# One block instead of four: a gated cross-attention and expert layer on a hand-drawn memory plan, with its first loads in pieces

## The chip, the cores and the metric

The kernel runs on one core of a Trainium2 chip. The metric is the device time of one execution in microseconds (us), less is better. A core has five engines with instruction queues of their own: TensorE (PE), VectorE (DVE), ScalarE (ACT), GpSimd (POOL) and SyncE (SP), which here issues nearly all loads. Engines wait for one another by semaphores. Operands lie in SBUF (128 partitions), matmul results in the eight banks of PSUM.

## The reference, cut to what matters

```python
# x, ctx: (4, 1024, 512) f32; 16 heads of 32; 8 experts 512 -> 2048 -> 512
q = layernorm(x) @ W_q ; k, v = split(ctx @ W_kv)
attn = softmax((q k^T + position_bias) * sqrt(32))      # per batch and head, 1024 x 1024
x = x + tanh(g_xattn) * ((attn v) @ W_proj)
z = layernorm(x)
e = argmax(mean over tokens of z @ Wr + br)             # one expert per batch
x = x + tanh(g_ffn) * (relu(z @ W1[e] + b1[e]) @ W2[e] + b2[e])
```

All is f32. The kernel gets near f32 from the faster fp32r matmuls by splitting each operand into a high half (rounded to fp32r) and a low half (the rest) and adding three products (high x high, high x low, low x high).

## The kernel before

Four functions run one after another, each with semaphores, SBUF and PSUM of its own and one `nc.Block()`. At the end of a block all engines meet before the next block's first instruction. A loop over n is written by `repeat`: pass 0, a hardware loop over passes 1 to n - 2, pass n - 1. A tile t is 512 tokens: two per batch (u = 0, 1), eight in all.

**project_qkv** (lines 152 to 411). SP loads the key half of Wkv (L199), the context cin (L208), the value half (L211), x (L213) and Wq (L216), 1 MB each. DVE splits the key weights (L298 high, L300 low), rounds the context (c_hi, L306) and subtracts half of c_lo (L336), POOL the other half (L237), then DVE splits the value weights, takes the statistics of x and z (L311 to L323), splits Wq. PE waits for all of the key weights' and the context's halves and then computes, tile by tile, four key products (48 matmuls, L370), four value products with the transposes of z between them (L396), four query products. ACT takes the high half of each result (L253), DVE the low half (L329), and ACT stores both (L258) to q_scr, k_scr and v_scr in device memory.

**attention** (lines 414 to 686). For each of 16 heads there are 32 tiles of 128 queries (8 per batch). SP loads q_pack, k_pack (L486, L490), v (L494) and the bias (L499). Per tile PE computes scores (two matmuls, L627), DVE adds the bias and finds the row's bound (L566), ACT takes the exponent and row sum (L602), POOL inverts the sum (L547) and scales (L551), PE transposes (eight, L646) four tiles later (LAG), DVE and ACT copy one half each to probsT (L476, L584), and PE multiplies with v (L658) in pairs of key blocks, 13 tiles later (PV0). At the end of a group ACT copies the result (L589) and stores it by four DMAs (L594). PE's order in a tile is scores, outputs, transposes, written out by hand; after the last head a tail of 13 steps holds the last transposes and outputs. Then SP has Wproj and the first two y tiles loaded (L533, L692) and DVE splits Wproj (L575, L577).

**project_out** (lines 696 to 933). ACT rounds y (y_hi, L806); DVE subtracts the first y_lo (L838), POOL the others (L776). PE makes four products a tile (L894, 48 matmuls) and the transposes of z2 (L901) of the tile before. DVE adds the gated result to x (x1, L849) and takes statistics (L853 to L864), POOL makes z2 (L785 to L793), ACT copies its transposes with their sums (L826) and stores x1 and z2T (L819, L830). After the last tile the router runs: DVE sums (L871), 32 small matmuls (L930), the best expert of each batch (L875 to L884).

**expert_ffn** (lines 936 to 1146). SP reads the batch's expert (L978) and loads its weights in 16 chunks of two 256 KB DMAs into four slots (L984, L986). DVE splits each chunk (L1069, L1071). PE computes the next hidden chunk (`hidden`, 12 matmuls, L1114) and then this chunk's part of the result (`result`, 12 matmuls, L1126). ACT makes the relu twice (L1048, L1051), DVE the low half (L1083). POOL adds the gated b2 to x1 (L1024), DVE the result (L1096), ACT stores the tile (L1036).

```python
def repeat(eng, n, body):
    body(0)
    with eng.Fori(1, n - 1) as i:
        body(i)
    body(n - 1)
```

## Time and profile before

| what | value |
| --- | --- |
| time, median of 3 runs | 2158.36 us (2154.7 to 2159.28) |
| the profiled execution | 2158.69 us |
| its span, first to last instruction | 2156.9 us |
| mean granted clock of TensorE | 0.987 of full |
| memory traffic | 342 MB, mean 159 GB/s |

The profile is one execution recorded on the chip. Busy times are per engine; "idle before" is how long an engine stood still ahead of an instruction, and the name behind the arrow is the work that released it. PEld is the loading of weights into PE, beside its matmuls. PEclk is the clock granted to PE as a share of full speed. A matmul's own duration is modelled and overlaps the next, so starts are read.

### The profile page before, as it was taken

The page shows a single profiled execution, that of the slowest core. Times are in us where ns is not written, and L with a number is a line of the kernel's source. Part 1 is how long each engine was busy: PE and PEld are TensorE (multiplying, and loading weights), DVE is VectorE, ACT ScalarE, POOL GpSimd, SP SyncE. Part 2 cuts the span into 40 slices and gives each one's busy share as a digit, 9 for nine tenths or more (in the row PEclk, how much of TensorE's full clock was granted, in tenths as well). Part 3 has the DMA queues.
Part 4 walks back from the last instruction along what each step waited for, and adds up shares of the span by engine and source line. Part 5 has one row for each costly group of instructions (what it writes and reads, how often), then busy time and mean ns, then how long its engine had stood idle before and what let it go on. Part 6 is the DMA issues. An engine that isn't in the chain of part 4 may idle for free. (4 is left out here: it accounts for less than half of the span.)

```text
span 2156.9 us, 42587 instructions
## 1 busy us (share of the span) xinstructions
PE 2079.2 (96%) x14112; PEld 1608.2 (75%) x14112; DVE 1494.4 (69%) x2299; ACT 1179.2 (55%) x2067; POOL 917.9 (43%) x892
## 2 busy tenths in 40 slices
PE   7999979999999999999999998969999999999998
PEld 5888856767777777777777776858888887888887
DVE  6344439999999999999999995445555654556554
ACT  1222239888888898888889883322222222222222
POOL 1121117777777777777777774631101100011010
PEclk9999989999999999999999999979999999999999
DMA  6664477444655654555466433963434434344341
GB/s 242 245 213 179 173 235 197 137 129 137 170 148 159 173 158 117 142 156 162 142 175 169 132 116 126 316 253 122 155 101 157 143 117 147 109 145 158 99 133 55
DMA packets 163204, 342.02 MB, mean 159 GB/s; under 512 B 19250, under 2 KB 52018, under 8 KB 161074
## 3 DMA queue, kind: packets, MB, share of 16 engines
q1 hardware_dynamic: 115570, 265.39, 40.9%
q10 hardware_dynamic: 47552, 75.52, 9.6%
q8 instruction: 53, 0.87, 0.2%
q14 instruction: 29, 0.24, 0.0%
HBM read 265.34 MB, written 75.50 MB: 158 GB/s over the span
## 5 line engine op out<-in xcount | busy, mean ns | idle before, releaser
L566 DVE CUSTOM_DVE_ANT_0 xs<-scores_ps,bias_sb 128x1024 f32<-128x1024 f32 x512 | 624.3, 1220 | 79.6 <-PE scores_ps L627 79.6
L602 ACT ACTIVATE xs<-xs,exp_bias 128x1024 f32<-128x1024 f32 x512 | 589.1, 1151 | 122.8 <-DVE exp_bias L566 117.5
L551 POOL TENSOR_SCALAR xs<-xs,inv_sum 128x1024 f32<-128x1024 f32 x512 | 569.3, 1126 | 41.4 <-POOL inv_sum L547 38.3
L646 PEld LDWEIGHTS pT_ps<-ident,xs 128*128 128x128 f32 x4096 | 460.3, 141 | 159.6 <-POOL xs L551 87.3
L646 PE MATMUL pT_ps<-ident,xs 128*128 128x128 f32 x4096 | 548.1, 277 | 16.6 <-ACT probsT L584 15.0
L627 PE MATMUL scores_ps<-k_pack,q_pack 128*128 128x512 f32 x1024 | 367.7, 441 | 13.2 <-DMA k_pack<-k_scr 12.3
L1048 ACT ACTIVATE h_full<-h_ps,b_sb 128x512 f32<-128x512 f32 x128 | 88.1, 689 | 530.1 <-PE h_ps L1114 530.1
L476 DVE COPY probsT<-pT_ps 128x512 f32<-128x512 f32 x512 | 351.4, 686 | 16.9 <-PE pT_ps L646 16.7
L1114 PE MATMUL h_ps<-zT,w_hi 128*128 128x512 f32 x1024 | 318.9, 393 | 12.0 <-DVE w_lo L1071 9.5
L1083 DVE TENSOR_TENSOR h_lo<-h_full,h_hi 128x512 fp32r<-128x512 f32 x128 | 95.8, 748 | 301.4 <-ACT h_hi L1051 301.3
L584 ACT ACTIVATE probsT<-pT_ps 128x512 f32<-128x512 f32 x512 | 296.3, 579 | 3.0 <-PE pT_ps L646 3.0
L658 PE MATMUL y_ps<-probsT,v_sb 128*32 128x256 f32 x4096 | 273.5, 385 | 0.6 <-ACT y_stage L589 0.6
L547 POOL TENSOR_TENSOR inv_sum<-row_sum,minus_one 128x2 f32<-128x2 f32 x256 | 178.0, 695 | 219.4 <-ACT xs L602 219.1
L1114 PEld LDWEIGHTS h_ps<-zT,w_hi 128*128 128x128 f32 x1024 | 193.9, 190 | 53.4 <-issue 11.6
L1024 POOL TENSOR_TENSOR x<-x,b_gated 128x512 f32<-128x512 f32 x32 | 51.9, 1651 | 405.8 <-DMA x<-x_scr 405.8
L658 PEld LDWEIGHTS y_ps<-probsT,v_sb 128*32 128x32 f32 x4096 | 107.9, 109 | 136.4 <-issue 92.5
L1114 PE MATMUL h_ps<-zT,w_lo 128*128 128x512 f32 x512 | 200.9, 392 | 0.0
L1126 PE MATMUL y_ps<-w_hi,h_hi 128*128 128x512 f32 x512 | 199.5, 390 | 0.0
L1126 PE MATMUL y_ps<-w_lo,h_hi 128*128 128x512 f32 x512 | 199.5, 390 | 0.0
L1126 PE MATMUL y_ps<-w_hi,h_lo 128*128 128x512 f32 x512 | 199.5, 390 | 0.0
L627 PEld LDWEIGHTS scores_ps<-k_pack,q_pack 128*128 128x128 f32 x1024 | 156.5, 193 | 15.9 <-DMA k_pack<-k_scr 12.7
L1071 DVE TENSOR_TENSOR w_lo<-w_raw,w_hi 128x1024 fp32r<-128x1024 f32 x128 | 164.6, 1286 | 4.4
(93 smaller groups left out, 2189.7 us busy)
## 6 DMA issues: line engine op xcount, KB each, us to landing
bias_sb<-bias SPq DMA_DIRECT2D x128, 512.0 KB, 5.7
q_pack<-q_scr SPq DMA_DIRECT2D x128, 256.0 KB, 4.8
k_pack<-k_scr SPq DMA_DIRECT2D x128, 256.0 KB, 5.3
w_raw<-W1c SPq DMA_DIRECT2D x128, 256.0 KB, 2.7
w_raw<-W SPq DMA_DIRECT2D x128, 256.0 KB, 2.9
k_scr<-qk_out ACTq DMA_DIRECT2D x32, 512.0 KB, 3.5
q_scr<-qk_out ACTq DMA_DIRECT2D x32, 512.0 KB, 7.6
cin<-ctxT SPq DMA_DIRECT2D x8, 1024.0 KB, 5.1
```

Of the source, the lines that this page charges most:

```text
L476: copy(probsT[:, b % 2, half * 4:half * 4 + 4, qt * P:(qt + 1) * P], pT_ps[:, pT_bank(jt, half), :].rearrange("p (k q) -> p k q", q=P)).th ...
L547: pool.tensor_tensor(inv_sum[:, i:i + 2], row_sum[:, i:i + 2], minus_one[:, :], ALU.pow).then_inc(inverted, 1)
L551: pool.tensor_scalar(xs[:, k, :], xs[:, k, :], inv_sum[:, k:k + 1], 0.0, ALU.mult, ALU.add).then_inc(normalised, 1)
L566: dve.tensor_tensor_reduce(out=xs[:, j % NX, :], in0=scores_ps[:, j % 2, :], in1=bias_sb[:, qt, :], scale=-INV_SCALE, scalar=3.4e38, op0=A ...
L584: return act.activation(out, in_, ACT.Copy)
L602: act.activation(xs[:, i, :], xs[:, i, :], ACT.Exp, bias=exp_bias[:, i:i + 1], scale=-1.0, accum_out=row_sum[:, i:i + 1]).then_inc(exp_rea ...
L627: last = pe.matmul(scores_ps[:, j % 2, half * TB:(half + 1) * TB], q_pack[:, b, qt * P:(qt + 1) * P], k_pack[:, b, half * TB:(half + 1) * TB],
L646: last = pe.transpose(pT_ps[:, pT_bank(j, half), k * P:(k + 1) * P], xs[:, j % NX, kt * P:(kt + 1) * P], ident[:, :])
L658: last = pe.matmul(y_ps[DH * q:DH * q + DH, 0:QW], v_sb[:, b, kt, :], probsT[:, b % 2, kt, q * QW:(q + 1) * QW], start=(kt == 0), stop=(kt ...
L1071: dve.tensor_tensor(w_lo[:, slot, :, :], w_raw[:, slot, :, :], raw(w_hi[:, slot, :, :]), ALU.subtract).then_inc(w_lo_ready, 1)
L1114: last = pe.matmul(h_ps[:, f % 2, :], w[:, f % NW, 0, cs], zT[:, u, l, ct, :], start=(ct == 0 and i == 0), stop=(ct == CT - 1 and i == 2))
L1126: last = pe.matmul(y_ps[:, j, :], a[:, f % 2, js], w[:, f % NW, 1, :], start=(f == 0 and i == 0), stop=(f == NF - 1 and i == 2))
```

## The change

There is one block for everything. All SBUF tensors lie at offsets written by hand, so that a stage's tensors lie over dead ones of the stage before, and PSUM is one tensor of eight banks whose use is assigned by number. No two stages are separated by a meeting of all engines; their order on each queue, and semaphores, hold them apart.

At the start the key weights and tile 0's context come in four pieces each, alternating, then the value weights in four; DVE splits each weight piece and subtracts the context's low half, ACT rounds the context, the value weights and Wq; PE makes tile 0's four key products together, piece by piece. In tile 0 the transposes of z stand before and behind the last value product.

Between the query products of the last tile stand the scores of attention's tiles 0 to 3, with their bias and exponents; the heads' loop begins at tile 4. q_pack and k_pack are one tensor. The first packs, biases and v are loaded while the tiles of later batches are still projected. In the last head ACT (high) and POOL (low) split Wproj in quarters (at tiles 2, 10, 18, 26 and 6, 14, 22, 30), and ACT and DVE split the first y tile in quarters in the last four tiles. The tail of attention on PE is interleaved with the four products of the projection's tile 0.

The projection's tiles are unrolled. The router runs per batch: batch b's expert is chosen in tile 2b + 3, the last one's inside the first expert tile. The first expert's z and four weight chunks are loaded, and z and two chunks split, ahead of the projection's last tile; PE begins the experts' first two hidden chunks before the last tile's z2 transposes. b2 has a load of its own, later. The last tile of the result is stored in four pieces.

The diff, cut to its core:

```diff
+    def at(self, name, kb, shape, dt=F32):
+        return self.nc.alloc_sbuf_tensor_at(name, shape, dt, offset=SBUF0 + kb * KB)
...
-        ident = top.enter_context(nc.sbuf_tensor("ident", [P, P], F32))
-        experts = top.enter_context(nc.sbuf_tensor("experts", [1, B, 8], U32))
-        project_qkv(nc, x, ctxT, Wq, Wkv, q_scr, k_scr, v_scr, ident)
-        proj = ProjectionInputs(nc, top, CT, HB, T)
-        attention(nc, bias, Wproj, q_scr, k_scr, v_scr, y_scr, ident, proj, B, T, S, H, DH, INV_SCALE)
-        ffn = FfnInputs(nc, top, CT, HB)
-        project_out(nc, x, g_xattn, Wr, br, y_scr, x1_scr, z2_scr, ident, experts, proj, ffn)
-        expert_ffn(nc, g_ffn, W1c, b1c, W2, b2, x1_scr, z2_scr, experts, out, ffn, B, T)
...
+        wkv_raw, wq_raw = at("wkv_raw", 0, [P, CT, 2 * D]), at("wq_raw", 32, [P, CT, D])
+        qk_out = at("qk_out", 16, [P, 4, 2, TB], F32R)
+        z = at("z", 56, [P, TT, D])
+        xin, cin = at("xin", 64, [P, HB, TT, D]), at("cin", 80, [P, HB, CT, TB])
+        wkv_hi, wkv_lo = at("wkv_hi", 96, [P, CT, 2 * D], F32R), at("wkv_lo", 112, [P, CT, 2 * D], F32R)
+        c_hi, c_lo = at("c_hi", 128, [P, CT, TB], F32R), at("c_lo", 136, [P, CT, TB], F32R)
+        z_hi, z_lo = at("z_hi", 144, [P, CT, TB], F32R), at("z_lo", 152, [P, CT, TB], F32R)
...
+        pack = at("pack", 0, [P, B, 2, T], F32R)
+        bias_sb = at("bias_sb", 32, [P, NQ, S])
+        xs = at("xs", 64, [P, NX, S])
+        probsT = at("probsT", 96, [P, 2, NKT, T])
...
+        block = top.enter_context(nc.Block())
+        def scores_bank(j):
+            return bank[:, 2 * (j % 2):2 * (j % 2) + 2, :].rearrange("p a n -> p (a n)")
+        def pT_bank(j, half):
+            return 4 + (2 * j + half) % 3
+        Y_BANK, Z2T_BANK, H_BANK = 7, 4, 6
+        ROUTE_BANK = (7, 7, 7, 4)
...
+            Wk = Wkv.rearrange("(c p) n -> p c n", p=P)
+            for ct in range(CT):
+                sp.dma_start(wkv_raw[:, ct, 0:D], Wk[:, ct, 0:D]).then_inc(wk_loaded[ct], 16)
+                sp.dma_start(cin[:, 0, ct, :], ctxT[0, ct * P:(ct + 1) * P, 0:TB]).then_inc(c_first[ct], 16)
+            for ct in range(CT):
+                sp.dma_start(wkv_raw[:, ct, D:2 * D], Wk[:, ct, D:2 * D]).then_inc(wv_loaded[ct], 16)
...
+            def first_head():
+                sp.wait_ge(wk_lo_ready, CT)
+                sp.wait_ge(wv_lo_ready, CT)
+                sp.wait_ge(wq_lo_ready, 1)
+                for i in range(4):
+                    sp.wait_ge(qk_stored[i], 16 * 2 * HB)
+                load_pack(0, 0)
+                for qt in range(6):
+                    load_bias(0, qt)
+                sp.wait_ge(v_stored, 16)
+                load_v(0, 0)
+                for i in range(4):
+                    sp.wait_ge(qk_stored[i], 16 * 2 * HB * 2)
+                load_pack(0, 1)
+                sp.wait_ge(v_stored, 32)
+                load_v(0, 1)
+                sp.wait_ge(zT_ready, CT * NT)
+                load_bias(0, 6)
+                load_bias(0, 7)
+                for i in range(4):
+                    sp.wait_ge(qk_stored[i], 16 * 2 * NT)
+                sp.wait_ge(v_stored, 16 * B)
+                for b in (2, 3):
+                    load_pack(0, b)
+                    load_v(0, b)
+                sp.dma_start(wp_raw[:, :, :], Wproj.rearrange("(c p) n -> p c n", p=P)).then_inc(wp_loaded, 16)
...
+            load_y(0, 0, 0)
+            load_y(1, 0, 1)
+            load_x(0, 0, 0)
+            load_x(1, 0, 1)
+            for t in range(2, NT - 1):
+                load_y(t, t // HB, t % HB)
+                load_x(t, t // HB, t % HB)
+            load_y(NT - 1, B - 1, HB - 1)
...
+            sp.wait_ge(expert_ready, 1)
+            first_expert = expert_of(0)
+            sp.wait_ge(z_stored[0], 16)
+            load_z(0)
+            for f in range(NW):
+                load_w(first_expert, 0, f)
+            load_b1(first_expert, 0)
+            load_x(NT - 1, B - 1, HB - 1)
...
+                    if is_last(h, H) and j % 8 == 6:
+                        ct = j // 8
+                        pool.wait_ge(wp_hi_ready, ct + 1)
+                        pool.tensor_tensor(wp_lo[:, ct, :], wp_raw[:, ct, :], raw(wp_hi[:, ct, :]), ALU.subtract
+                                           ).then_inc(wp_lo_ready, 1)
...
+            for ct in range(CT):
+                act.wait_ge(c_first[ct], 16)
+                copy(c_hi[:, ct, :], cin[:, 0, ct, :]).then_inc(c_hi_first, 1)
+            for ct in range(CT):
+                act.wait_ge(wv_loaded[ct], 16)
+                copy(wkv_hi[:, ct, D:2 * D], wkv_raw[:, ct, D:2 * D]).then_inc(wv_hi_ready, 1)
...
+                    if is_last(b, B) and u == HB - 1:
+                        exponent(0, 0)
+                        exponent(1, 1)
+                        take_hi(t, 2 * CT, CT)
+                        take_hi(t, 2 * CT + 1, CT + 1)
+                        store(q_scr, t, b, u, 0, CT)
+                        store(q_scr, t, b, u, 1, CT + 1)
+                        exponent(2, 2)
+                        take_hi(t, 2 * CT + 2, CT + 2)
+                        store(q_scr, t, b, u, 2, CT + 2)
+                        exponent(3, 3)
+                        take_hi(t, 2 * CT + 3, CT + 3)
+                        store(q_scr, t, b, u, 3, CT + 3)
...
+                    if is_last(h, H):
+                        if j % 8 == 2:
+                            ct = j // 8
+                            if ct == 0:
+                                act.wait_ge(wp_loaded, 16)
+                            copy(wp_hi[:, ct, :], wp_raw[:, ct, :]).then_inc(wp_hi_ready, 1)
+                        if j >= TILES - CT:
+                            ct = j - (TILES - CT)
+                            if ct == 0:
+                                act.wait_ge(y_loaded[0], 32)
+                            copy(y_hl[:, 0, 0, ct, :], y[:, 0, ct, :]).then_inc(y_hi_first, 1)
...
+                if t == NT - 3:
+                    split_hi(0, 0)
...
+            for j in range(TT):
+                act.wait_ge(res_ready, TT * (NT - 1) + j + 1)
+                act.dma_start(out[(NT - 1) * TB + j * P:(NT - 1) * TB + (j + 1) * P, :], x1[:, HB - 1, j, :]
+                              ).then_inc(out_stored[HB - 1], 16)
...
+            for ct in range(CT):
+                dve.wait_ge(wk_loaded[ct], 16)
+                dve.tensor_copy(wkv_hi[:, ct, 0:D], wkv_raw[:, ct, 0:D]).then_inc(wk_hi_ready, 1)
+                dve.wait_ge(wk_hi_ready, ct + 1)
+                dve.tensor_tensor(wkv_lo[:, ct, 0:D], wkv_raw[:, ct, 0:D], raw(wkv_hi[:, ct, 0:D]), ALU.subtract
+                                  ).then_inc(wk_lo_ready, 1)
+                dve.wait_ge(c_hi_first, ct + 1)
+                dve.tensor_tensor(c_lo[:, ct, :], cin[:, 0, ct, :], raw(c_hi[:, ct, :]), ALU.subtract
+                                  ).then_inc(c_lo_first, 1)
...
+                        dve.wait_ge(c_lo_ready, NT - 1)
+                        add_bias(0, 0)
+                        add_bias(0, 1)
+                        take_lo(t, 2 * CT, CT)
+                        take_lo(t, 2 * CT + 1, CT + 1)
+                        add_bias(0, 2)
+                        take_lo(t, 2 * CT + 2, CT + 2)
+                        add_bias(0, 3)
+                        take_lo(t, 2 * CT + 3, CT + 3)
...
+                if t == NT - 2:
+                    split_z(0, 0)
+                    split_chunk(0, 0, 1)
+                    split_chunk(1, 1, 1)
...
+            def first_keys():
+                for ct in range(CT):
+                    pe.wait_ge(wk_lo_ready, ct + 1)
+                    pe.wait_ge(c_lo_first, ct + 1)
+                    for i in range(CT):
+                        for n, (a, m) in enumerate(((0, 0), (0, 1), (1, 0))):
+                            last = pe.matmul(bank[:, 4 + i, :], w_kv[a][:, ct, i * P:(i + 1) * P], cs[m][:, ct, :],
+                                             start=(ct == 0 and n == 0), stop=(ct == CT - 1 and n == 2))
+                        if ct == CT - 1:
+                            last.then_inc(out_ready, 1)
...
+                    seam = is_last(b, B) and u == HB - 1
+                    if seam:
+                        scores(0, 0, 0)
+                        scores(1, 1, 0)
+                    for ot in range(CT):
+                        if seam and ot >= 2:
+                            scores(ot, ot, 0)
...
+                    if isinstance(h, int) and n == LAG:
+                        pe.wait_ge(dve_out, 2 * CT * NT)
...
+            tail_transposes(0)
+            tail_transposes(1)
+            for j in range(4):
+                outputs_at(H, j)
+            project(0, 0)
+            tail_transposes(2)
+            tail_transposes(3)
+            outputs_at(H, 4)
+            project(0, 1)
+            for j in range(5, PV0):
+                outputs_at(H, j)
+            project(0, 2)
+            project(0, 3)
...
+            for t in range(NT - 1):
+                pe.wait_ge(y_lo_ready, t + 1)
+                for j in range(TT - 1):
+                    project(t + 1, j)
+                if t and t % 2 == 0:
+                    router(t // 2 - 1)
+                z2_transposes(t, 0)
+                z2_transposes(t, 1)
+                project(t + 1, TT - 1)
+                z2_transposes(t, 2)
+                z2_transposes(t, 3)
...
+            pe.wait_ge(route_ready, B - 1)
+            hidden(0, 0, 0)
...
+                        if begin and f == 0:
+                            z2_transposes(NT - 1, 0)
+                            z2_transposes(NT - 1, 1)
+                        if begin and f == 3:
+                            router(B - 1)
                         result(t, f)
+                        if begin and f == 0:
+                            z2_transposes(NT - 1, 2)
+                            z2_transposes(NT - 1, 3)
...
```

## Rows read from the trace of the kernel before

**Rows 1.** The page's first part: busy time, share of the span, instructions.

```profile
PE 2079.2 (96%) x14112; PEld 1608.2 (75%) x14112; DVE 1494.4 (69%) x2299; ACT 1179.2 (55%) x2067; POOL 917.9 (43%) x892
```

**Rows 2.** What PE waited for: us in total, times, longest us.

```profile
PE pT_ps L646 <- ACT probsT L584: 15.0, 17, 1.0
PE out_ps L370 <- POOL c_lo L237: 14.1, 1, 14.1
PE scores_ps L627 <- DMA k_pack<-k_scr: 12.3, 1, 12.3
PE h_ps L1114 <- DVE w_lo L1071: 9.5, 2, 8.6
...
PE zT_ps L901 <- POOL z L793: 7.0, 2, 6.6
PE h_ps L1114 <- issue: 2.5, 1, 2.5
```

**Rows 3.** The timeline of the start: start us, us, engine, line, operation.

```profile
5.82 1.23 DVE L298 CAST wkv_hi<-wkv_raw 128x2048 fp32r<-128x2048 f32 x1 [5.82 <-DMA wkv_raw<-Wkv]
7.08 2.29 DVE L300 TENSOR_TENSOR wkv_lo<-wkv_raw,wkv_hi 128x2048 fp32r<-128x2048 f32 x1
...
14.11 0.77 PE L370 MATMUL out_ps<-c_hi,wkv_hi 128*128 128x512 f32 x1 [14.11 <-POOL c_lo L237]
...
41.24 1.23 DVE L306 CAST c_hi<-cin 128x2048 fp32r<-128x2048 f32 x1 [6.94 <-PE out_ps L370]
```

**Rows 4.** A stretch's busy times, granted clock (PEclk), DMA share, GB/s.

```profile
1446.73:1451.00 4.27, 4.27 (x10) 3.44 (x11) 1.23 (x2) 0.00 (x0) 1.04 (x1) 0.50 1.04 377
```

**Rows 5.** The chain that ended last, experts: start us, us, matmuls.

```profile
1446.73 8.13 PE h_ps L1114 x24
1454.86 2.72 PE y_ps L1126 x12
...
1802.80 4.58 PE h_ps L1114 x12
```

**Rows 6.** DMA throughput of the first 16 us, in 40 slices.

```profile
GB/s 0 0 0 0 77 20 123 374 404 410 410 410 399 374 410 399 410 410 410 405 410 410 410 410 410 399 394 369 410 410 384 410 405 404 410 410 410 410 410 410
```

**Rows 7.** DMA issues by size: KB each, median us from issue to landing.

```profile
w_raw<-W1c SPq DMA_DIRECT2D x128, 256.0 KB, 2.7
```

**Rows 8.** Groups of instructions: busy us, mean ns, idle before.

```profile
L253 ACT ACTIVATE qk_out<-out_ps 128x512 fp32r<-128x512 f32 x64 | 38.3, 598 | 153.1 <-PE out_ps L370 79.9 <-DVE qk_out L329 35.9 <-DMA q_scr<-qk_out 35.8
L237 POOL TENSOR_TENSOR c_lo<-cin,c_hi 128x2048 fp32r<-128x2048 f32 (+1 forms) x8 | 35.6, 4452 | 202.7 <-DVE c_hi L306 202.7
```

**Rows 9.** The timeline from the queries into attention.

```profile
298.24 0.57 SPq L486 DMA_DIRECT2D q_pack<-q_scr  x1
...
305.49 2.07 PE L627 MATMUL scores_ps<-k_pack,q_pack 128*128 128x512 f32 x4 [12.29 <-DMA k_pack<-k_scr]
...
319.91 1.22 DVE L566 CUSTOM_DVE_ANT_0 xs<-scores_ps,bias_sb 128x1024 f32<-128x1024 f32 x1
...
321.65 1.22 DVE L566 CUSTOM_DVE_ANT_0 xs<-scores_ps,bias_sb 128x1024 f32<-128x1024 f32 x1
...
331.56 1.07 PE L658 MATMUL y_ps<-probsT,v_sb 128*32 128x256 f32 x16
```

**Rows 10.** Scores alone in a stretch of one head: PE busy, PEld, clock, DMA.

```profile
1225.44:1286.77 61.33, 22.79 (x64) 9.68 (x64) 1.00 0.42 131
```

**Rows 11.** The timeline from the last scores to the projection.

```profile
1299.97 0.71 PE L627 MATMUL scores_ps<-k_pack,q_pack 128*128 128x512 f32 x2
...
1320.79 0.77 PE L894 MATMUL y_ps<-wp_hi,y_hi 128*128 128x512 f32 x1 [7.03 <-DVE y_lo L838]
```

**Rows 12.** Busy times of ten microseconds of the projection (columns as rows 4).

```profile
1380.00:1390.00 10.00, 10.00 (x53) 8.29 (x52) 4.85 (x12) 2.53 (x8) 6.16 (x5) 1.00 0.76 263
```

**Rows 13.** The timeline at the projection's last matmul.

```profile
1424.34 0.39 PE L894 MATMUL y_ps<-wp_hi,y_lo 128*128 128x512 f32 x1
```

**Rows 14.** The timeline of the end: the last instruction.

```profile
2152.29 0.38 ACTq L1036 DMA_DIRECT2D out<-x  x1
```

More of the change, by code:

```diff
@@ L24 @@
 EPS = 1e-5
+SBUF0 = 16512
+KB = 1024
+SMALL = 206 * KB
 def wait_count(eng, sem, n):
@@ new lines, in gated_block @@
+        wp_hi, wp_lo = at("wp_hi", 172, [P, CT, D], F32R), at("wp_lo", 180, [P, CT, D], F32R)
+        y = at("y", 188, [P, HB, CT, TB])
+        wr_sb, br_sb = small("wr_sb", [P, CT, NE]), small("br_sb", [1, NE])
+        gates = small("gates", [P, 4])
+        gate, gate_t, gate4, gate_t4 = (gates[:, i:i + 1] for i in range(4))
+        shift = small("shift", [P, TT])
+        z_sum, z_tot = small("z_sum", [P, CT, B, HB]), small("z_tot", [P, CT, B])
+        route, best = small("route", [1, B, NE]), small("best", [1, B, 8])
@@ new lines, in head_loads @@
+            def head_loads(h):
+                if isinstance(h, int) and h == 0:
+                    first_head()
+                    return
+                load_pack(h, 0)
+                load_pack(h, 1)
+                load_v(h, 0)
+                load_pack(h, 2)
+                load_bias(h, 0)
+                load_bias(h, 1)
+                load_v(h, 1)
+                for qt in range(2, NQ):
+                    load_bias(h, qt)
+                load_pack(h, 3)
+                load_v(h, 2)
+                load_v(h, 3)
@@ L220, in _ @@
+            repeat(sp, B, expert_loads)
         @block.gpsimd
@@ new lines, in store_result, with expert @@
+            def store_result(t, u):
+                act.wait_ge(res_ready, TT * (t + 1))
+                act.dma_start(out[bass.ds(t * TB, TB), :].rearrange("(j p) n -> p j n", p=P), x1[:, u, :, :]
+                              ).then_inc(out_stored[u], 16)
+            store_x1(NT - 1)
+            act.wait_ge(z_stored[1], 16 * (B - 1))
+            def expert(b):
+                for u in range(HB):
+                    t = HB * b + u
+                    begin = isinstance(t, int) and t == 0
+                    for f in range(NF):
+                        hidden(NF * t + f, b, f)
+                        if begin and f == 1:
+                            for ct in range(CT):
+                                take_z2(NT - 1, ct)
+                            store_z2(NT - 1)
+                        if f == 2 and not begin:
+                            store_result(t - 1, (u + 1) % HB)
+                        if f == NF // 2 and not (is_last(b, B) and u == HB - 1):
+                            wait_count(act, chunk_done, NF * t)
+                            split_hi(t + 1, (u + 1) % HB)
@@ L626, in scores @@
                 for half in range(2):
-                    last = pe.matmul(scores_ps[:, j % 2, half * TB:(half + 1) * TB],
-                                     q_pack[:, b, qt * P:(qt + 1) * P], k_pack[:, b, half * TB:(half + 1) * TB],
-                                     start=True, stop=True)
+                    last = pe.matmul(bank[:, 2 * (j % 2) + half, :], pack[:, b, 0, qt * P:(qt + 1) * P],
+                                     pack[:, b, 1, half * TB:(half + 1) * TB], start=True, stop=True)
@@ new lines, in heads, with project @@
+                    transposes(n - LAG, (j - LAG) % TILES)
+            repeat(pe, H, heads)
+            def project(t, j):
+                u = t % HB
+                if t:
+                    pe.wait_ge(x1_ready, TT * (t - 1) + j + 1)
+                else:
+                    pe.wait_ge(biased, ALL - 1 + j // 2)
+                for ct in range(CT):
+                    if t == 0 and j == 0:
+                        pe.wait_ge(y_lo_first, ct + 1)
+                        pe.wait_ge(wp_lo_ready, ct + 1)
+                    for n, (a, w) in enumerate(((0, wp_hi), (0, wp_lo), (1, wp_hi))):
+                        last = pe.matmul(bank[:, j, :], y_hl[:, u, a, ct, j * P:(j + 1) * P], w[:, ct, :],
@@ new lines, in router, with hidden @@
+                last.then_inc(route_done, 1)
+            for t in range(NT - 1):
+                pe.wait_ge(y_lo_ready, t + 1)
+                for j in range(TT - 1):
+                    project(t + 1, j)
+                if t and t % 2 == 0:
+                    router(t // 2 - 1)
[4 more added lines that the diff above has]
+                z2_transposes(t, 3)
+            def hidden(t, u, f):
```

1285 lines of the change are left out of this document (565 added, 720 removed).

## The prediction

> **What bounds the kernel now.** I read the page's engine shares first: TensorE (PE) is busy 2079.2 us of a span of 2156.9, so at most 77.7 us can come from filling its idle time [rows 1]. The list of what PE waited for, with the rows of the one wait that is left out of it, says where they lie [rows 2, 11]: 14.1 before its first matmul, 12.3 before the first scores, 7.0 before the output projection, 6.6 (of the 7.0 on the POOL row) and 8.6 (of the 9.5 on the w_lo row) around the router and the first expert. The reader is to see that each long wait occurs once, at the start or at a block's border. Only the 15.0 on ACT is spread: 17 waits of at most 1.0, about one a head. The stages themselves are PE work without gaps, and the change leaves their loops as they are.
>
> An idle stretch costs twice. After it PE runs at the lower of its two levels, 1.2 GHz: for 4.27 us the granted clock is 0.50, with ten matmuls, 0.427 us each [rows 4], where twelve in a row take 2.72 at 2.4 GHz, 0.227 each [rows 5]. The border in front of the experts took 8.13 for 24 matmuls in place of 5.44. Even 2.5 us of idleness was enough: behind the one wait on "issue" twelve matmuls took 4.58 [rows 2, 5].
>
> **The start (pieces).** Now DVE splits 1 MB of key weights, ACT does nothing, and PE begins at 14.11, behind POOL's part of the context split; tile 0's values end at 41.2 (when DVE's next c_hi is let go), its queries 48 matmuls later, at 52.1 [rows 3]. In the change eight pieces of 256 KB alternate, weights and context. Data flows at 410 GB/s from about 2.7 us on [rows 6], so a piece is 0.64 us: the first weights are there at 3.9, the first context at 4.6, the last of the eight at 8.4 (a 256 KB load later on lands 2.7 after issue [rows 7], so nothing is much sooner). DVE per piece: a quarter of 1.23, and of 2.29 twice (weights' low, context's low) [rows 3], 1.6 with its waits; ACT's copy of the context is 0.60 [rows 8]. PE begins at 6.0. Its 48 key matmuls (ten slow) end at 18.8 and are never behind DVE's 1.6 a piece. Three value products follow to 27.0. x, queued behind the twelve pieces, lands at 14; its statistics stand behind four low halves on DVE, and with some 6 us for the chain to z (an estimate) z is there at 26.4, in time. The transposes' second half now comes after the last value product, with ACT and DVE behind it: PE idles 1.5 to 34.8. Queries end at 45.7. DVE prepares tile 1 as long as now, and delays its first key by about 0.4. **Gain 6.0**; bounds 3 (pieces share the bandwidth and all come late; z late) to 8 (the whole shift of PE's start).
>
> **Border 1, queries to attention.** Before: PE idles 12.3 before the scores at 305.49, so its queries end at 293.2 [rows 2, 9]. Then the fill: up to the first output matmuls at 331.56 PE issues 14 pairs of scores and 9 groups of transposes. A steady tile costs 61.33/32 = 1.917 [rows 10], its outputs 0.53 of it (1.07 per two tiles [rows 9]), so scores with transposes are 1.4 (0.5 and 0.9). 11.5 x 1.4 = 16.1 of work in 26.1: 10.0 more lost. Sum 22.3. After: pack, bias and v are loaded by SP in tiles 5 to 7 (SP's order: behind the last x load, whose wait is for tile 5's z); four tiles' scores stand between the last query products. What is late next: behind the last product ACT still has exponent(3), which waits for DVE's bias of tile 3, then the high half, then DVE the low half, and PE waits for that low half before tile 4's scores, since pT shares its banks: 2.8 us idle. After 2.5 of it the clock fell [rows 5], so I add 1.5 for a slow stretch. Then tiles 4 to 13 go at DVE's pace of 1.74 (two starts of its bias in succession [rows 9]) against PE's 1.4: 3.4. Sum 7.7. Packs 2 and 3 wait for the last query stores, but have until tile 16, 24 us later. **Gain 14.6**; bounds 9 (the fill at half clock as long as now) to 20 (2.3 lost).
>
> **Border 2, attention to projection.** Before: from the last scores at 1299.97 to the fourth product's end, 1320.79 + 4.27 + 38 x 0.227 = 1333.7 [rows 11, 4, 5], 33.7 us. After, the work in it is 0.5 of scores, 5 groups of transposes at 0.9, seven pairs of outputs at 1.07, 48 matmuls at 0.227: 23.4. Added waits: the last copies of ACT and DVE stand behind the first half's y_hi and y_lo (0.60 and 0.57 each, four of each): 1.1. And the last head now carries Wproj's split: four ACT copies of 0.60 and four POOL subtractions of 1.1 (a quarter of 4.45 [rows 8]). ACT is busy in nine tenths of a tile, and one more small copy on it per head already gives the waits of up to 1.0, so these eight hit covers of some tenths: 0.4 each, 3.0. 27.5. **Gain 6.2**; bounds 1 (each inserted operation at full length) to 11 (all hidden).
>
> **Border 3, router and experts.** Before: from the last projection matmul (1424.34 + 0.23 [rows 13]) to the end of the second hidden chunk (1446.73 + 8.13 [rows 5]) 30.3 us. The work: six groups of four transposes at 0.45, 24 matmuls, 5.44, the router 0.3: 8.4. After: batch 0's expert is known in tile 3, so SP loads z and four weight chunks (3 MB) during tiles 4 to 6, ahead of the last x; DVE splits z and two chunks (2.29 + 2 x 1.76 = 5.8 by size [rows 3]) inside tile 6, whose PE work is 48 matmuls and four groups, 12.7; of ten projection microseconds DVE is busy in 4.85 [rows 12], so 6.2 of its own. That fits, but tile 7's x1 is late, so z2 of tile 7 is ready only after the second hidden chunk: 2.0 of stalls. **Gain 19.9**; bounds 14 (the loads come late through the full DMA, or DVE and POOL hold each other up) to 22.
>
> **End.** The last store is a quarter: now 4.6 us from its issue at 2152.29 to the end of the span [rows 14], a 256 KB transfer 2.7 [rows 7]. **Gain 1.7**, 0.5 to 2.5.
>
> **At nothing:** the router's pieces (DVE has the time in each tile), gates and tables (ACT, before its last copies), the unrolled projection, and b2 (POOL needs it a full tile later). The loop over experts keeps its one stop on "issue", 2.5 idle and 1.9 slow. The trace shows such a stop once in all loops: the fourteen middle passes of the heads jump back thirteen times without one [rows 2], and by that the sum has nothing for jumps. The Trainium skill, "Runtime: NRT & Kernel Launch", Instruction fetch mechanics, says that a taken branch outside the fetched pages must first fetch its target; by it each jump back could cost, now or after, and that is the fourth rival below.
>
> **Sum.** 6.0 + 14.6 + 6.2 + 19.9 + 1.7 = 48.4. The profiled execution took 2158.7 (0.3 over the median shown, 2158.36), so **2110.3 us**. Bounds: 27.5 to 63.5, that is 2095.2 to 2131.2.
>
> **Rivals.**
> *The seams leak* (0.16): borders 1 and 2 at their lower bounds, 9 and 1: 2110.3 + 5.6 + 5.2 = 2121.1. For: ACT nearly full in the last head; a slow clock that lasted through the old fill. Against: POOL and DVE have room.
> *It doesn't interleave at border 1* (0.05): SP takes its queue in order, and if pack 0 is asked for only at the end of the queries, PE waits the 7.3 us from the pack's issue at 298.24 to the scores [rows 9], as now: 4.5 more than my 2.8, and 2 of slow clock: 2116.8. Against: its waits are for batch 0's stores, long done.
> *The seams close* (0.15): everything at the upper bounds, 2095.2. For: PE has other work at every border. Against: the 2.8 and 3.4 follow from orders written down.
> *Jumps begin to cost, slower* (0.04): with one program per engine for all stages, the heads' loop (13 jumps back) and the queries' loop (1) stop PE as the experts' loop does, 2.5 + 1.9 = 4.4 each: 14 x 4.4 = 61.6 lost against 48.4 won, 2110.3 + 61.6 = 2171.9. It decides from 11 such stops on. For: the one stop on "issue". Against: the same body jumps freely now. The Trainium skill's rule, cited above, speaks for it too; by the rows the heads' jumps are free.
>
> **Numbers.** Forecast 0.60, its own range 2101 to 2119. The overall range of 2096 to 2127 takes in the leaking seams and half of the closing ones, and leaves out the jumps. A measurement of this kernel can tell about 0.2%, 4.3 us: faster by more 0.94, within 0.02 (some ten to twelve jumps stopping), slower 0.04.
>
> **What would show it.** PE's waits: no single one over 3.5 us but the first, about 6.0; an idle spot of 2 to 3 before the fifth scores; low half of wq done before the queries; head-long windows unchanged at 64 score matmuls in 61.3; small waits on ACT or POOL in the last head, 3 in sum; the first expert matmul within 2 us of the last transposes of tile 6; granted clock 1.00 at borders 2 and 3. The forecast is wrong if steady tiles take longer than 1.92, if PE waits on "issue" in loops, or if z or weights of expert 0 are what the first expert matmul waits for.

## The result, and the profile after

The changed kernel takes **2130.9 us** (median of 4 runs, 2126.2 to 2132.4) against 2157.6 of the kernel before (4 runs, 2154.7 to 2159.3) on the same chip: ratio 0.9874, 95% interval 0.9855 to 0.9893. It is faster by 26.7 us where the prediction said 48.4, and 2130.9 lies above the range of 2096 to 2127. The profiled execution took 2131.5 (span 2129.7). Busy shares after, beside [rows 1]:

```profile
PE 2075.4 (97%) x14112; PEld 1605.0 (75%) x14112; DVE 1491.6 (70%) x2312; ACT 1188.3 (56%) x2083; POOL 929.3 (44%) x894
```

What PE waited for after, beside [rows 2] (us in total, times, longest us):

```profile
PE bank L1049 <- ACT probsT L513: 15.7, 18, 1.0
PE bank L1014 <- DVE z_lo L814: 8.5, 1, 8.5
PE bank L1126 <- POOL z L486: 8.1, 2, 5.1
PE bank L990 <- DVE c_lo L795: 6.6, 1, 6.6
PE bank L1049 <- DVE probsT L844: 3.1, 3, 1.9
PE bank L1163 <- issue: 3.0, 1, 3.0
PE bank L979 <- DVE qk_out L774: 2.4, 1, 2.4
PE bank L967 <- issue: 1.7, 1, 1.7
```

The waits on DMA, y_lo, c_lo and w_lo that the change was to remove are gone or halved. Two long ones are not as forecast: 8.5 us on z_lo, in the middle of a stage in which the old kernel waited 0.7 for it, and 5.1 us on POOL's z, with 3.0 before it. Laid beside each other by the starts of what PE does, the two traces give (us; a plus is time won; tile 7's queries are taken to begin with the scores that stand before them in the changed kernel):

| Stretch on PE | before | after | won | forecast |
|---|---|---|---|---|
| tile 0's queries begin | 40.96 | 34.84 | +6.1 | 6.0 |
| from there to tile 7's queries | 241.2 | 253.2 | **-12.0** | 0 |
| tile 7's queries to the first outputs | 49.4 | 33.0 | +16.4 | 14.6 |
| first outputs to the last scores | 968.4 | 968.1 | +0.3 | 0 |
| last scores to the end of tile 0's four products | 34.3 | 29.9 | +4.4 | 6.2 |
| from there to the experts' third hidden chunk | 123.2 | 111.6 | **+11.5** | 19.9 |
| the experts from there to the last matmul | 693.7 | 695.2 | -1.5 | 0 |
| last matmul to the end of the span | 5.8 | 3.8 | +2.0 | 1.7 |

The expectations below say 253.4 and 16.6 for 253.2 and 16.4; the reading of these marks had been 0.2 us off.

**The loss inside the queries.** The timeline between 182 and 207 us, SP's and ACT's rows and PE's wait:

```profile
182.08 0.37 SPq L254 DMA_DIRECT2D xin<-x  x1
182.69 0.57 ACTq L531 DMA_DIRECT2D q_scr<-qk_out  x1
182.69 0.57 SPq L265 DMA_DIRECT2D pack<-q_scr  x1
...
185.29 3.47 SPq L278 DMA_DIRECT2D bias_sb<-bias  x6
...
192.80 1.27 SPq L273 DMA_DIRECT2D v_sb<-v_scr  x1
193.92 0.60 ACT L513 ACTIVATE qk_out<-bank 128x512 fp32r<-128x512 f32 x1 [8.92 <-DMA q_scr<-qk_out]
...
206.85 2.37 PE L1014 MATMUL bank<-ident,z 128*128 128x128 f32 x8 [8.47 <-DVE z_lo L814]
```

SP was held up to here by the last x load. Then no wait stood before pack 0, six biases, v, pack 1 and v: 5.3 MB went out in 11 us, beside tile 4's four q stores. Those stores are what ACT waits for before it writes its four slots again, for tile 5's keys. In the run "one tile later" below, where no wait held them up, ACT wrote the first slot 4.0 us after its store was issued (216.29 and 220.24) and the others 2.7 us apart; here it waited from 185.0 to 193.9. Busy times of that stretch, all engines (after the lengths: PE, PEld, DVE, ACT, POOL, then granted clock, DMA share, GB/s):

```profile
194.00:200.00 6.00, 4.38 (x24) 3.33 (x22) 1.38 (x2) 1.12 (x2) 0.00 (x0) 1.00 1.04 416
200.00:206.00 6.00, 0.00 (x0) 0.00 (x0) 1.38 (x2) 1.72 (x3) 0.00 (x0) 0.74 1.05 403
206.00:212.00 6.00, 5.01 (x15) 3.95 (x16) 2.77 (x4) 2.35 (x5) 0.00 (x0) 0.50 1.03 357
212.00:218.00 6.00, 6.00 (x26) 4.92 (x25) 0.00 (x0) 1.20 (x2) 0.00 (x0) 0.91 0.17 65
```

DMA is full up to 212, PE stands for 8.5 us, and the granted clock is 0.50 (the lower level) from 206 to 212: 15 matmuls, against 26 in the six microseconds from 212 on.

**The router's border.** z2, POOL's four tensor_scalar, for tiles 5, 6 and 7 (timeline, POOL; DVE's split beside it):

```profile
1387.08 3.05 POOL L486 TENSOR_SCALAR z<-x,rstd,shift 128x512 f32<-128x512 f32 x4 [0.17 <-POOL shift L479]
...
1399.41 2.29 DVE L867 TENSOR_TENSOR zT_u<-z_in,zT_u 128x2048 fp32r<-128x2048 f32 x1 [1.44 <-ACT zT_u L513]
1399.73 7.84 POOL L486 TENSOR_SCALAR z<-x,rstd,shift 128x512 f32<-128x512 f32 x4 [0.17 <-POOL shift L479]
1402.34 1.59 DVE L876 TENSOR_TENSOR w_lo<-w_raw,w_hi 128x1024 fp32r<-128x1024 f32 x1
...
1407.62 1.90 PE L1126 MATMUL bank<-ident,z 128*128 128x128 f32 x8 [2.97 <-POOL z L486]
...
1417.54 7.02 POOL L486 TENSOR_SCALAR z<-x,rstd,shift 128x512 f32<-128x512 f32 x4 [0.17 <-POOL shift L479]
...
1424.61 1.82 PE L1126 MATMUL bank<-ident,z 128*128 128x128 f32 x8 [5.15 <-POOL z L486]
```

The same four instructions take 3.05 us for tile 5 and 7.84 and 7.02 for tiles 6 and 7, where DVE splits z and weights beside them, and PE waits for both. The granted clock was 0.61 from 1408 to 1412 and 0.60 from 1424 to 1428.

### The profile page after: what moved, and what is told of

Same layout as the page of the kernel before. It is cut to its first block, busy times and chain, and to the rows that moved or that the text cites. A ratio compares the mean times of both kernels' runs of the same rounds, so it can differ in the third digit from the quotient of the medians.

```text
span 2129.7 us, 42445 instructions
## 1 busy us (share of the span) xinstructions
PE 2075.4 (97%) x14112; PEld 1605.0 (75%) x14112; DVE 1491.6 (70%) x2312; ACT 1188.3 (56%) x2083; POOL 929.3 (44%) x894
## 4 chain that ended last, share of the span: by engine, by line
PE 91%; issue 3%; DVE 2%; ACT 2%; DMA 1%; POOL 1%; ACTq 0%; DVEq 0%; SPq 0%; POOLq 0%
PE bank L1049 22%; PE bank L1163 16%; PE bank L1178 16%; PE bank L1060 12%; PE bank L979 11%; PE bank L967 9%; PE bank L1099 4%; DMA q_scr<-qk_out 1%; ACT xs L547 1%; PE bank L1126 1%; ACT probsT L513 1%; POOL z L486 1%; PE bank L1014 1%; PE bank L990 1%; DVE xs L784 0%
## 5 line engine op out<-in xcount | busy, mean ns | idle before, releaser
L784 DVE CUSTOM_DVE_ANT_0 xs<-bank,bias_sb 128x1024 f32<-128x1024 f32 x512 | 624.2, 1219 | 72.4 <-PE bank L979 72.4
L1049 PEld LDWEIGHTS bank<-ident,xs 128*128 128x128 f32 x4096 | 457.8, 141 | 164.1 <-POOL xs L454 84.8
L1049 PE MATMUL bank<-ident,xs 128*128 128x128 f32 x4096 | 546.1, 276 | 20.1 <-ACT probsT L513 15.7
L979 PE MATMUL bank<-pack 128*128 128x512 f32 x1024 | 363.8, 436 | 2.4 <-DVE qk_out L774 2.4
L844 DVE COPY probsT<-bank 128x512 f32<-128x512 f32 x512 | 351.3, 686 | 20.5 <-PE bank L1049 20.4
L1163 PE MATMUL bank<-zT_u,w_hi 128*128 128x512 f32 x1024 | 317.3, 391 | 3.2 <-issue 3.0
L513 ACT ACTIVATE probsT<-bank 128x512 f32<-128x512 f32 x512 | 297.2, 580 | 9.3 <-PE bank L1049 9.3
L1060 PE MATMUL bank<-probsT,v_sb 128*32 128x256 f32 x4096 | 274.2, 386 | 0.0
L1178 PE MATMUL bank<-w_hi,h_hi 128*128 128x512 f32 x512 | 200.2, 391 | 0.0
L1163 PE MATMUL bank<-zT_u,w_lo 128*128 128x512 f32 x512 | 200.2, 391 | 0.0
```

The lines of the kernel that those rows point to most:

```text
L513: return act.activation(out, in_, ACT.Copy)
L784: dve.tensor_tensor_reduce(out=xs[:, j % NX, :], in0=scores_bank(j), in1=bias_sb[:, qt, :], scale=-INV_SCALE, scalar=3.4e38, op0=ALU.add, ...
L844: dve.tensor_copy(probsT[:, b % 2, 0:4, qt * P:(qt + 1) * P], bank[:, pT_bank(jt, 0), :].rearrange("p (k q) -> p k q", q=P)).then_inc(dve_ ...
L979: last = pe.matmul(bank[:, 2 * (j % 2) + half, :], pack[:, b, 0, qt * P:(qt + 1) * P], pack[:, b, 1, half * TB:(half + 1) * TB], start=Tru ...
L1049: last = pe.transpose(bank[:, pT_bank(j, half), k * P:(k + 1) * P], xs[:, j % NX, kt * P:(kt + 1) * P], ident[:, :])
L1060: last = pe.matmul(bank[DH * q:DH * q + DH, Y_BANK, 0:QW], v_sb[:, b, kt, :], probsT[:, b % 2, kt, q * QW:(q + 1) * QW], start=(kt == 0), ...
```

## The experiments

Twelve kernels were run, each compared with the kernel before on its chip; times below stand against 2130.9 of the changed kernel (the kernel before was at 2157.7, 2158.5 and 2158.1 beside them). Differences under some 3 us between two of them are not told apart. For the four runs that differ from the changed kernel by 4.1 to 5.7 us the interval of the ratio still overlaps the changed kernel's 0.9855 to 0.9893; there the traces have to bear the reading out.

**The loads, spread.** In SP's `first_head`:

```
+ (pack 0, l)  sp.wait_ge(out_ready, 62 + 2 * l)
+ (bias qt)    sp.wait_ge(out_ready, 66 + 2 * qt)
+ (pack 1, l)  sp.wait_ge(out_ready, 78 + 2 * l)
```

> The loads that SP sends in one burst when TensorE is at the keys of tile 5 (pack 0, biases 0 to 5, v, pack 1, v) are spread over tiles 5 to 7, one or two for each product. Theory A (the burst delays ScalarE's q and k stores, and through the four slots of qk_out the whole stage): the stretch from the queries of tile 0 to the queries of tile 7 goes from 253.4 back to about 241 to 243 us, the wait of 8.5 us for z_lo is gone, and the time falls by 9 to 12 us, to 2119 to 2122. Rival B (the stretch lost its 12 us to something else, such as code, order or the pieces at the start): the stretch stays at 251 to 254 and the time at 2131. Rival C (the loads are as dear wherever they stand beside the stores): the wait breaks up into several smaller ones and under 4 us come back.

Measured: 2119.1 (ratio 0.9822, 0.9809 to 0.9835), 11.8 us less; tile 0's queries to the first outputs took 274.3 us and not 286.2; the wait for z_lo is gone. Rivals B and C fall, and the burst is at fault. The first load now also goes out later than tile 4's stores, so this run does not yet say whether the spreading or the later start helped.

**The burst one tile later.**

```
+ sp.wait_ge(out_ready, 72)
  load_pack(0, 0)
```

> The same burst, whole, one tile later (SP waits for 72 finished products, the start of tile 6). Theory A (burst against stores): the wait for z_lo moves one tile later with it, and the stretch stays within 2 us of 253.4, the time within 2 us of 2131. Rival B (not the burst): the wait stays where it was, in tile 5's part near 207 us. Rival C: the burst is harmless where the stores do not meet it, and the time falls by over 5 us.

Measured: 2118.9 (0.9824, 0.9811 to 0.9838). That was against theory A as I had put it, and the time is rival C's: the burst is as big and meets tile 5's q stores (ACT's stores issued from 216 to 226 us landed in 7.5 as a median, 11.1 at most), yet no wait for them came. Two things differ in the trace: there is no x load ahead of the burst any more, and the first q store was issued 1.2 us before the burst, not with it. So it isn't the amount of traffic in the stage. That it counts whether the burst stands ahead of the q stores is theory A2, and the next two test it. No run puts the burst beside the stores without the x load ahead, so what the x load adds to it stays open.

**The burst behind tile 4's stores.**

```
+ for i in range(4):
+     sp.wait_ge(qk_stored[i], 16 * 2 * 5)
  load_pack(0, 0)
```

> The burst starts once the four q stores of tile 4 have landed, some 8 us later than in the changed kernel, and goes out whole. Theory A2 (only the q stores of tile 4 are at stake, since the keys of tile 5 want their four slots again within 1 to 2 us; a k store may be late by 10 us, its slot is wanted a dozen products later): all of the loss is gone, as in the paced version: no wait for z_lo, time 2118 to 2121. Rival (the amount of traffic in tile 5 counts, wherever it starts): half of the loss or more stays, 2125 to 2131.

Measured: 2117.2 (0.9805, 0.9792 to 0.9819): all of it back with one wait (for the four stores), the burst whole. From tile 0's queries to tile 7's PE takes 241.3 us, as in the paced version; one tile later it is 241.4, in the changed kernel 253.2, in the kernel before 241.2. The loss in this stage is thus 11.9 us; what the times differ by beyond that lies within what two runs differ by. The landing of tile 4's q stores in us, first of the changed kernel, then of this one:

```profile
  ACT qk_out L513: 17.8, 4
...
DMA to landing us min/median/max: 11.1/15.0/18.7
```

```profile
  ACT qk_out L515: 6.6, 3
...
DMA to landing us min/median/max: 7.2/7.7/8.2
```

The first line is how long ACT waited for them in sum, and how often. The x load stands 0.6 us ahead of the stores in both (180.74 and 181.34 here), so by itself it does not bring the landing over 8.2. With a landing of 7.7 us ACT still waits, but PE does not; with 15.0 PE waits too.

**Only half of the burst there.** The six biases moved behind tile 7's transposes:

```
- for qt in range(6): load_bias(0, qt)
...
  sp.wait_ge(zT_ready, CT * NT)
+ for qt in range(NQ): load_bias(0, qt)
```

> A smaller burst at the old place: pack 0, v, pack 1, v (2.3 MB) go out beside the q stores of tile 4 as in the changed kernel, the six bias loads (3 MB) only in tile 7 with the last two. By theory A2 the landing of the q stores falls from a median of 15.0 us by some 3 to 5 us (two of the four stand behind pack 0, the others behind less than before), and TensorE's wait for z_lo of 8.5 us shrinks to 0 to 4 us: time 2119 to 2126. If the four packs' loads alone do the harm the wait stays over 6 us; if the biases alone, it is 0. If the biases now come too late for attention, a wait of VectorE's first additions near 300 us grows instead.

Measured: 2125.2 (0.9843, 0.9829 to 0.9856), 5.7 less. Landing fell to 13.4, less than I had expected, ACT's waits from 17.8 to 13.9, and PE's for z_lo to 4.6 and 0.5, more than the 0 to 4 expected. The biases carry about half of the loss, the packs and v, by subtraction, the rest.

**z2 on ScalarE.** For tiles 6 and 7 (tile 7 between the first two hidden chunks):

```
+ act.activation(z2[:, j, :], x1[:, t % HB, j, :], ACT.Identity,
+                bias=shift[:, j:j + 1], scale=rstd[:, j:j + 1])
```

> The normalisation z2 of tiles 6 and 7 is done by ScalarE (four activations of some 0.6 us) and not by GpSimd (7.8 and 7.0 us beside VectorE's splits). Theory D (GpSimd's z2 is stretched by VectorE's two-operand splits, and this is what made border 3 dearer than forecast): TensorE's waits for z2 of 3.0 and 5.1 us shrink to under 0.5 and under 2, and the time falls by 5 to 8 us, to 2123 to 2126. Rival E (z2 was only the last of several things late there, with x1, the router or ScalarE's queue right behind): new waits take their place and the time falls by under 3 us.

Measured: 2119.2 (0.982, 0.9806 to 0.9833), 11.7 less, more than theory D gave. PE's waits here:

```profile
PE bank L1178 <- DVE w_lo L891: 4.2, 2, 3.8
PE bank L1064 <- DVE probsT L859: 3.1, 3, 1.9
...
PE bank L1141 <- ACT z L698: 1.6, 1, 1.6
```

The 8.1 for z2 became 1.6. From the last transposes of tile 5 to the last of tile 7 PE needs 24.9 us and not 34.8: 9.8 less, 6.5 of it idle time; the other 3.3 is the clock, 1.00 in these two windows and in the others from 1396 to 1420:

```profile
1408.00:1412.00 4.00, 4.00 (x20) 3.33 (x19) 2.35 (x8) 2.02 (x6) 1.23 (x3) 1.00 0.84 152
1416.00:1420.00 4.00, 4.00 (x25) 3.45 (x23) 2.52 (x3) 1.92 (x6) 2.28 (x2) 1.00 1.02 406
```

The remaining 2 us lie within what two runs differ by.

**DVE's splits wait for z2.**

```
  if t == NT - 2:
+     dve.wait_ge(z2_ready, NT - 1)
      split_z(0, 0)
```

> VectorE's three splits in tile 6 (split_z and the two chunks) wait until z2 of tile 6 is done, so that GpSimd runs its four tensor_scalar alone. Theory D: z2 of tile 6 takes 3.0 to 3.6 us in place of 7.84, the wait of 3.0 us for it is gone, but x1 of tile 7 comes 2 to 4 us later and so does z2 of tile 7: the wait of 5.1 us grows to 6 to 8; net 0 to 2 us either way. Rival F (GpSimd's duration there is set by something else, such as DMA traffic to SBUF): z2 of tile 6 still takes over 6 us.

Measured: 2131.0 (0.9871, 0.9856 to 0.9886), no change, as theory D said. POOL's and DVE's rows:

```profile
1398.95 3.04 POOL L486 TENSOR_SCALAR z<-x,rstd,shift 128x512 f32<-128x512 f32 x4 [0.17 <-POOL shift L479]
...
1402.02 2.29 DVE L867 TENSOR_TENSOR zT_u<-z_in,zT_u 128x2048 fp32r<-128x2048 f32 x1 [4.83 <-POOL z L486]
...
1404.95 1.23 DVE L876 TENSOR_TENSOR w_lo<-w_raw,w_hi 128x1024 fp32r<-128x1024 f32 x1
...
1416.01 6.87 POOL L486 TENSOR_SCALAR z<-x,rstd,shift 128x512 f32<-128x512 f32 x4 [0.17 <-POOL shift L479]
```

Apart from each other both engines are fast (3.04; 1.23 in place of 1.59), with DMA nearly as full as before (391 GB/s from 1399 to 1402, against 414 in the changed kernel), so rival F falls. But the statistics of tile 7 now come later in DVE's queue, z2 of tile 7 still takes 6.87 beside DVE's splits, and PE is there sooner: its wait grew to 5.9, and 2.8 on the route came. The Trainium skill, "SBUF — State Buffer", in the section on the two separate sides, says that VectorE, when it reads two operands from SBUF, and GpSimd take a shared pair of ports under an exclusive lock, for a whole instruction each. By that rule the two take turns, and the trace agrees: 3.04 us for POOL's four alone and 4.74 for DVE's three subtractions alone (2.29, 1.23, 1.22) make 7.78, and POOL's four took 7.84 beside them.

**The splits late.** As they would be without the prefetch of expert work into tile 6:

```
- if t == NT - 2:
+ if t == NT - 1:
      split_z(0, 0); split_chunk(0, 0, 1); split_chunk(1, 1, 1)
```

> The split of z and of the first two expert chunks by VectorE stands behind the statistics of tile 7 and not of tile 6. Theory D: z2 of tile 6 takes 3.04 us and TensorE's wait of 3.0 us for it is gone, but hidden(0) then waits for w_lo until VectorE is through with tile 7: 6 to 9 us of new wait; net 2 to 7 us slower, 2133 to 2138. If it is not slower, splitting early bought nothing in this kernel.

Measured: 2126.5 (0.9858, 0.9843 to 0.9873), *faster* by 4.4; I had forecast slower. The wait for w_lo came as expected, once, but both waits for z2 went:

```profile
PE bank L1163 <- DVE w_lo L876: 6.5, 2, 5.9
```

One idle of 5.9 is cheaper than 3.0 and 5.1: from tile 5's last transposes to the third hidden chunk PE took 32.7 us and not 35.6. So in the changed kernel the early splits bring nothing and seem to cost some 3 us. Whether they pay with z2 on ACT is not shown, as no run has z2 on ACT and the splits late. Tile 7's statistics show the turns in this run with single instructions:

```profile
1409.44 2.28 DVE L867 TENSOR_TENSOR zT_u<-z_in,zT_u 128x2048 fp32r<-128x2048 f32 x1
1409.62 2.98 POOL L475 TENSOR_TENSOR rstd<-var_eps,minus_half 128x4 f32<-128x4 f32 x1 [8.35 <-DVE var_eps L919]
```

An operation of POOL on 128x4 numbers, which takes 1.01 in the changed kernel, ends 0.9 us after DVE's subtraction does, as if it had begun only then.

**y's last chunk later.** At border 2:

```
- y_lo_chunk(CT - 1)
  for j in range(LAG):
      copy_half(H, j)
+     if j == 1: y_lo_chunk(CT - 1)
```

> At border 2 VectorE's last chunk of y_lo (it waits for ScalarE's y_hi) moves behind two of the four copies of probsT that TensorE's last transposes wait for. Theory G (this chunk in the queue ahead of the copies makes the waits of 1.94 us and 0.93 us, and the slow clock after them): 1.5 to 3.5 us less, 2127.5 to 2129.5. Rival H (the copies are late because of VectorE's and ScalarE's whole load in the last tiles, or the projection of tile 0 then waits for the chunk): within 1 us of 2131.

Measured: 2126.3 (0.9851, 0.9836 to 0.9866), 4.6 less, over theory G's upper end. DVE's rows of the changed kernel:

```profile
1293.10 0.68 DVE L849 TENSOR_TENSOR y_hl<-y,y_hl 128x512 fp32r<-128x512 f32 x1
1294.88 1.50 DVE L849 TENSOR_TENSOR y_hl<-y,y_hl 128x512 fp32r<-128x512 f32 x1 [1.11 <-ACT y_hl L513]
1296.31 1.28 DVE L844 COPY probsT<-bank 128x512 f32<-128x512 f32 x2
```

A subtraction that nobody needs yet waits 1.11 for ACT and takes 1.50, and two copies that PE needs stand behind it. With it gone from there the idle of 1.94 is gone and the clock stays up: windows of the changed kernel, then of this one, which is 2 to 5 us further on in its work:

```profile
1298.00:1301.00 3.00, 3.00 (x34) 1.42 (x24) 0.00 (x0) 0.33 (x1) 0.62 (x1) 0.59 0.95 330
1301.00:1304.00 3.00, 3.00 (x13) 2.38 (x12) 0.00 (x0) 0.00 (x0) 0.00 (x0) 0.85 0.02 5
```

```profile
1298.00:1301.00 3.00, 3.00 (x34) 2.15 (x32) 2.01 (x3) 1.35 (x3) 0.00 (x0) 1.00 0.31 110
1301.00:1304.00 3.00, 3.00 (x16) 2.18 (x12) 0.04 (x1) 1.92 (x2) 1.28 (x1) 1.00 0.05 13
```

From the last scores to tile 5's transposes PE took 98.6 us and not 102.4.

**The pieces at the start undone.** One transfer of 1 MB each:

```
- for ct in range(CT): sp.dma_start(wkv_raw[:, ct, 0:D], ...); sp.dma_start(cin[:, 0, ct, :], ...)
+ sp.dma_start(wkv_raw[:, :, 0:D], ...)
+ sp.dma_start(cin[:, 0, :, :], ...)
```

> The pieces at the start undone: the K half of the weights, the first context tile and the V half each come in one transfer of 1 MB, and the first split waits for the whole of it; all else as in the changed kernel. By the prediction's term for the start (6.0, 3 to 8) the first matmul goes from 6.6 us to 11 to 14 and the queries of tile 0 from 34.8 to 38 to 42; time 2134 to 2138. Rival (the pieces only move the wait from the first matmul to later ones, since the bandwidth is the same): under 2 us, 2131 to 2133.

Measured: 2135.0 (0.9896, 0.9881 to 0.9911), 4.1 more; first matmul at 10.28 (a little before the 11 to 14 expected), queries of tile 0 at 38.04. The pieces bring 3.2 of the 6.1 us won at the start, up to 5.0 against other versions with the same start, in which these queries begin between 33.0 and 34.84. The rest of the 6.1, 2.9 by subtraction, belongs to what else changed at the start: the split's new shares over ACT and DVE, and the order of PE.

**Border 1's interleaving undone.** On PE (and alike on DVE and ACT):

```
- if seam: scores(0, 0, 0); scores(1, 1, 0)
  for ot in range(CT):
-     if seam and ot >= 2: scores(ot, ot, 0)
      product(...)
+ if seam:
+     for j in range(4): scores(j, j, 0)
```

> The interleaving of tile 7's queries with the first four attention tiles undone on the three engines (scores, additions and exponentials stand behind the four query products); no barrier comes back and the prefetched loads stay. If the interleaving itself makes a good part of border 1's gain of 16.6 us, four additions and exponentials at 1.74 us each lie bare again: 5 to 8 us back, 2136 to 2139. If the gain is mostly the barrier and the loads behind it, under 3 us: 2131 to 2134.

Measured: 2131.5 (0.9875, 0.986 to 0.989), no difference; from tile 0's queries to the first outputs 288.2 us and not 286.2. The interleaving by itself brings some 2 of the 16.4 us. The rest is, by subtraction, the barrier and the packs that are there before they are needed; no kernel that loads them late was run.

**Together.** Paced loads, z2 on ACT, the chunk later:

> The paced loads, z2 of tiles 6 and 7 on ScalarE, and the last y_lo chunk later, together. If the three losses are apart from each other the gains add: 11.7 for the loads, 11.8 for z2, 0 to 3.5 for the chunk: 2104 to 2108. If they share a cause (such as the clock, or a loss that moves to the next border), over 2110.

Measured: **2104.3** (0.975, 0.9736 to 0.9763; 2102.5 to 2106.9), 26.6 us less than the changed kernel. The three gains seen one by one sum to 28.1, so they are three separate losses. PE's waits:

```profile
PE bank L1068 <- ACT probsT L519: 15.7, 18, 1.0
PE bank L1009 <- DVE c_lo L813: 5.5, 1, 5.5
PE bank L1182 <- issue: 3.1, 1, 3.1
PE bank L998 <- DVE qk_out L792: 2.4, 1, 2.4
```

Last, the same with the burst behind the stores and, at border 1, ACT's last `take_hi` ahead of its fourth exponential:

```
- exponent(3, 3)
  take_hi(t, 2 * CT + 3, CT + 3)
+ exponent(3, 3)
```

> As c1_all, but the burst whole behind the q stores of tile 4, and at border 1 ScalarE takes the last query product before its fourth exponential. Gains add: 2104.3 less 1.1 (the wait of 2.4 us for the last qk_out) and less up to 1.5 (burst against pacing): 2101.5 to 2104. If either is nothing: 2104 to 2105.

Measured: 2104.2 (0.9752, 0.9739 to 0.9765). The wait for qk_out went from 2.4 to 1.5, and the time stayed: too small to be told. Nothing was gained over pacing.

## Why the prediction was wrong

The direction and most of the places of gain were right; the size missed by 20.6 us, and the time fell out of the range. Two things went wrong: a step priced at nothing cost 12 us, and a term of 2 us came to 11.

- **The start**, 6.0: measured 6.1, with the idle of 1.7 before the queries (forecast 1.5). Right; but by the undone version only about half of it comes from the pieces.
- **Border 1**, 14.6: measured 16.4. PE's idle before the fifth scores was 2.4 (forecast 2.8), and the fill ran at 1.74 a tile as forecast. The 1.5 for a slow clock was wrong: the granted clock stayed at 1.00 from 300 to 308 us. That four tiles' scores between the query products would pay was part of the argument and brought only some 2 us. The working for before counts 14 pairs of scores and 9 groups of transposes up to the first outputs; the trace has 15 and 10, which makes the old fill's loss 9.6 and not 10.0.
- **The failed step**, the largest: in that same part "pack, bias and v are loaded by SP in tiles 5 to 7". I had SP's order and the wait that let it go, used them for when the loads would be there, and priced them at nothing. I did not ask what stood beside them on the DMA engines: ACT's q stores, and behind these, through the four slots, the whole pipeline. It cost 11.9 us: 241.3 to 241.4 in the three versions without it, 253.2 with it.
- **Border 3**, 19.9, bounds 14 to 22: measured 11.5, below its bound. The term that was mis-sized is "2.0 of stalls": 8.1 of idle and 3.3 of slow clock. "DVE and POOL hold each other up" was in the bounds, but with DVE's busy share as the measure ("that fits"). Over ten microseconds neither engine is full (4.85 and 6.16 [rows 12]), but the four tensor_scalar and the three subtractions fell into the same 8 us, and 3.0 became 7.8. With z2 on ACT the border gave 11.5 + 9.8 = 21.3, within the bounds.
- **Border 2**, 6.2: measured 4.4, inside 1 to 11. The 33.7 for before ends 0.6 us early (34.3 in the trace). The last head's eight inserted operations cost nothing to be seen (forecast 3.0), the last copies far more than 1.1: 3.8 to 4.6 came back when one chunk was moved.
- **The end**, 1.7: 2.0. **At nothing**: the experts' loop was 1.5 longer, and why is open.
- **The rivals.** Jumps cost nothing: the list of waits has one stop on "issue" in the experts' loop, as before, and the head loop was 0.3 us shorter. The leaking seams, 2121.1, came nearest in kind, but at the wrong borders. The range failed because every bound was put around a border, and none around the stages between.
- Of what would show it, "no single wait over 3.5 us but the first" was broken twice (8.5 and 5.1), which led straight to the two causes, and "granted clock 1.00 at borders 2 and 3" was broken at both (0.59 from 1298 to 1301, 0.61 and 0.60 at border 3).

## What to carry to other kernels

Removing a barrier lets every queue run ahead; for each load that is set free, ask whose store it will stand beside, and how soon that store's buffer is wanted again. One wait for those stores brought back the 11.9 us. Work moved early onto VectorE has to be weighed against what GpSimd does at that time, not against VectorE's free time. And before a last tile, look for operations in an engine's order that nobody needs yet and that wait for something.

## What was not expected of the hardware

- A 512 KB store beside full queues landed in 11.1 to 18.7 us; with the load burst behind the stores it was 7.2 to 8.2. A burst of the same size that was issued 1.2 us after the first store, with no 1 MB load just ahead of it, left the median at 7.5 (two k stores among the six).
- GpSimd's tensor_scalar on 128x512 took 0.76 us alone (3.04 for four) and 1.96 beside VectorE's subtractions (7.84 for four); VectorE's subtraction of 128x1024 went from 1.23 to 1.59 at the same time. At border 2 its subtraction of 128x512 went from 0.68 to 1.50 beside GpSimd's scaling.
- After 2.37 us of idleness at 303 us the granted clock stayed at 1.00; after 2.97 at 1407 and 8.5 at 206 it fell to the lower level (0.61 and 0.50 in the windows behind them). In front of the projection it was at 0.59 after four idles of 0.59 to 1.94 us, and at 1.00 with the last of them gone.
